# Vision tower block on one core: positions added by matmul, no Newton step, spread order, valid columns only, layer norm in pairs of tiles, expert choice in two parts

## The diff under test

- The position embedding is added by TensorE as one more matmul of the embedding's group (identity times positions), and the embedded tokens leave PSUM by a ScalarE copy instead of a VectorE add.
- The Newton step that refined the reciprocal root of the RMS norm is dropped; the scale goes into the clamp's tanh, which is two ScalarE operations instead of one. VectorE's one product that is left runs after the scan of step 3, not after step 2.
- The first u spread of step 3 for the next octet is issued at the end of an octet instead of in step 0 of the next.
- The products v and ch, and the matmuls that feed v and read ch, cover the 36 tokens of each image and leave out the separator column.
- The first layer norm runs in nine pairs of tiles, three in flight. ScalarE normalises (before: VectorE) and writes the doubled high channels itself; the copies into a staging buffer are gone; the logits of a pair follow in the same loop. The first three pairs are turned to tokens during the last octet.
- The experts are chosen for the first six tiles first, and for the other twelve in pieces between tiles 1 to 5. The first products of tile 0 come before that.
- The first third of the expert weights is loaded and split at the start of the kernel (by VectorE and GpSimd), so the second and third are split during the last two octets.

The core of the diff:

```diff
+            for dst, src in ((first_low, w13_low), (first_tail, w13_tail), (first_rest, w13_rest)):
+                sp.dma_start(dst, src[0]).then_inc(s_raw, 16)
...
-            raw_weights(0)
+            raw_weights(1)
             octet(OCTS - 2, 0, (OCTS - 1) // 2, False)
-            for q in range(1, GRPS):
-                sp.wait_ge(s_wlo, q * PIECES)
-                raw_weights(q)
+            sp.wait_ge(s_wlo, 2 * PIECES)
+            raw_weights(2)
...
+                    nc.tensor.matmul(bank(7 - half, 128, W), w_tok_sb[:, c, half * 128:half * 128 + 128],
+                                     patch_sb[:, par, c, :], start=(c == 0), stop=False)
                     if c == KC - 1:
-                        mm.then_inc(s_emb, 1)
+                        if not after and half == 0:
+                            pe.wait_ge(s_id, 16)
+                            pe.wait_ge(s_setup, 1)
+                        nc.tensor.matmul(images(bank(7 - half, 128, W)), id_sb[:, :],
+                                         pos_sb[:, half, :].unsqueeze(1).to_broadcast([128, OCT, SLOT]), start=False,
+                                         stop=True).then_inc(s_emb, 1)
 
...
-                    mm = nc.tensor.matmul(bank(i, 128, W), spread[rows, q, :], u[rows, par, k * W:(k + 1) * W],
+                    mm = nc.tensor.matmul(images(bank(i, 128, W))[:, :, 1:], spread[rows, q, :],
+                                          images(u[rows, par, k * W:(k + 1) * W])[:, :, 1:],
                                           start=True, stop=True, tile_position=(r * 32, 0))
                 mm.then_inc(s_b, 1)
...
                 pe.wait_ge(s_ch, CREDIT + o * STEPS + m + 1)
                 q, high = m // 2, m % 2
                 for i, (b, r) in enumerate(((4, 3), (5, 0), (5, 1)) if high else ((4, 0), (4, 1), (4, 2))):
-                    mm = nc.tensor.matmul(psum[r * 32:r * 32 + 32, b, 0:W], gather[:, q, :], ch[:, m % 2, i, :],
+                    mm = nc.tensor.matmul(images(psum[r * 32:r * 32 + 32, b, 0:W])[:, :, 1:], gather[:, q, :],
+                                          images(ch[:, m % 2, i, :])[:, :, 1:],
                                           start=False, stop=(q == 3), tile_position=(0, r * 32))
                 mm.then_inc(s_y, 1)
+
+            def to_tokens(b):
+
+                if b < EARLY:
+                    pe.wait_ge(s_v, OCTS * STEPS)
+                else:
+                    pe.wait_ge(s_norm, b - EARLY + 1)
+                pe.wait_ge(s_res, CREDIT + 2 * (((b + 1) * MW - 1) // TOK + 1))
+                for k in range(MT):
+                    cols, off = slice((b * MT + k) * 128, (b * MT + k + 1) * 128), k * D
+                    nc.tensor.transpose(psum[:, b % EARLY, off:off + D0], res_low[:, cols], id_sb[:, :])
+                    mm = nc.tensor.transpose(psum[:, b % EARLY, off + D0:off + D], res_high[0:D1, cols],
+                                             id_sb[0:D1, 0:D1])
+                mm.then_inc(s_rtr, 1)
...
+            def to_channels(b):
+                pe.wait_ge(s_norm, b + 1)
+                if b < EARLY:
+                    pe.wait_ge(s_res, CREDIT + 2 * OCTS)
+                else:
+                    pe.wait_ge(s_hout, CREDIT + 2 * (b - EARLY + 1))
+                for k in range(2 * MT):
+                    mm = nc.tensor.transpose(psum[:, 3 + b % EARLY, k * 128:(k + 1) * 128],
+                                             hn[:, b % EARLY, k % MT, k // MT * 128:(k // MT + 1) * 128], id_sb[:, :])
+                mm.then_inc(s_htr, 1)
...
+            def logits_turned(b):
+                pe.wait_ge(s_lgs, b + 1)
+                for t in range(b * MT, (b + 1) * MT):
+                    mm = nc.tensor.transpose(psum[:, 7, t * EXPERTS:(t + 1) * EXPERTS],
+                                             logits[:, t * 128:(t + 1) * 128], id_sb[0:EXPERTS, 0:EXPERTS])
+                mm.then_inc(s_gl, 1)
...
-                    if m + AHEAD < STEPS or next_states:
+                    if m and (m + AHEAD < STEPS or next_states):
                         pe.wait_ge(s_v, o * STEPS + m + AHEAD)
                         if m + AHEAD == STEPS:
                             pe.wait_ge(s_u, o + 2)
...
+                    if not next_states and m >= STEPS - EARLY:
+                        to_tokens(m - (STEPS - EARLY))
...
+                if next_states:
+                    pe.wait_ge(s_v, (o + 1) * STEPS + AHEAD)
+                    spread_u(1 - par, AHEAD)
                 add_states(o, par, STEPS - 1)
...
+            def tokens(x, par, k):
+                act.wait_ge(s_emb, x * 2 + k + 1)
+                fn(xt[:, par, k, :], psum[:, 7 - k, 0:W], ACT.Copy, s_xt)
 
...
 
-                    act.wait_ge(s_rms, x * 5 + 5)
-                    fn(zr[:, :, :], dl[:, :, :], ACT.Tanh, s_tanh, scale=1.0 / HALF, bias=clamp_bias[:, 0:1])
-                    act.wait_ge(s_tanh, x + 1)
+                    act.wait_ge(s_rms, x + 1)
+                    for k in range(2):
+                        fn(zr[:, k, :], dl[:, k, :], ACT.Tanh, s_tanh, scale=rms_scale[:, k:k + 1],
+                           bias=clamp_bias[:, 0:1])
+                    act.wait_ge(s_tanh, x * 2 + 2)
...
-            octet(OCTS - 2, 0, True, {4: 0})
-            octet(OCTS - 1, 1, False, {3: 1})
...
+            octet(OCTS - 2, 0, True, False, {4: 1})
+            octet(OCTS - 1, 1, False, False, {3: 2})
+
+
+            def norm(b):
+                act.wait_ge(s_nmr, b + 1)
+                for k in range(MT):
+                    own = dict(scale=rstd[:, b, k:k + 1], bias=nmr[:, b, k:k + 1])
+                    fn(hn[:, b % EARLY, k, 0:D0], psum[:, b % EARLY, k * D:k * D + D0], ACT.Identity, None, **own)
+                    i = fn(hn[:, b % EARLY, k, D0:].rearrange("p (c n) -> p c n", c=2),
+                           psum[:, b % EARLY, k * D + D0:(k + 1) * D].unsqueeze(1).to_broadcast([128, 2, D1]),
+                           ACT.Identity, None, **own)
+                i.then_inc(s_norm, 1)
+
+            def leading(b):
+                cols = slice(b * MW, (b + 1) * MW)
+                act.wait_ge(s_htr, b + 1)
+                if b >= EARLY:
+                    act.wait_ge(s_hout, CREDIT + 2 * (b - EARLY + 1))
+                fn(h_hi[:, cols], psum[:, 3 + b % EARLY, 0:MW], ACT.Copy, s_hcopy)
+                fn(tail_hi[:, b % EARLY, :], psum[:, 3 + b % EARLY, MW:2 * MW], ACT.Copy, s_hcopy)
+
+            def logits_out(b):
+                act.wait_ge(s_lg, b + 1)
+                fn(logits[:, b * MW:(b + 1) * MW], psum[0:EXPERTS, 6, 0:MW], ACT.Copy, s_lgs)
...
-            stage_batch(0)
-            split_weights(2)
-            with act.Fori(0, BATCHES - 1) as j:
-                act.wait_ge(s_rtr, CREDIT + (j + 1) * (BT // 2))
-                stage_batch(j + 1)
-                leading(j)
-            leading(BATCHES - 1)
...
+            for b in range(PAIRS):
+                norm(b)
+                if b >= 1:
+                    leading(b - 1)
+                if b >= 2:
+                    logits_out(b - 2)
+            leading(PAIRS - 1)
+            for b in (PAIRS - 2, PAIRS - 1):
+                logits_out(b)
...
-            def batch_rstd(j):
-                pool.wait_ge(s_ln, (j + 1) * (2 * BT + 1))
-                nc.gpsimd.tensor_tensor(rstd[:, :], mv_eps[:, :], minus_half[:, 0:1].to_broadcast([128, BT]),
+            octet(OCTS - 2, 0, True, {5: (6,), 6: (7,), 7: (8,)})
+            octet(OCTS - 1, 1, False, {0: (9, 10), 1: (11,), 4: (12,), 5: (13, 14), 6: (15, 16), 7: (17,)})
...
+            def root(b):
+                pool.wait_ge(s_ln, (b + 1) * (2 * MT + 1))
+                nc.gpsimd.tensor_tensor(rstd[:, b, :], mv_eps[:, b, :], minus_half[:, 0:1].to_broadcast([128, MT]),
                                         ALU.pow).then_inc(s_rstd, 1)
-
-            batch_rstd(0)
-            for i in range(2 * PIECES, 3 * PIECES):
-                weights_rest(i)
-            with pool.Fori(1, BATCHES) as j:
-                batch_rstd(j)
+                pool.wait_ge(s_rstd, b + 1)
+                nc.gpsimd.tensor_tensor(nmr[:, b, :], minus_mean[:, b, :], rstd[:, b, :], ALU.mult).then_inc(s_nmr, 1)
+
+            for b in range(PAIRS):
+                root(b)
...
...
                 if part == 6:
 
                     dve.wait_ge(s_msact, x * 2 + 2)
-                    V.scalar_tensor_tensor(out=rt[:, :], in0=rs[:, :], scalar=-0.5 / D, in1=rs[:, :],
-                                           op0=ALU.mult, op1=ALU.mult).then_inc(s_rms, 1)
-                    dve.wait_ge(s_rms, x * 5 + 1)
-                    V.scalar_tensor_tensor(out=rt[:, :], in0=psum[:, 6, 0:W], scalar=1e-6 * D, in1=rt[:, :],
-                                           op0=ALU.add, op1=ALU.mult).then_inc(s_rms, 1)
-                if part == 4:
-                    dve.wait_ge(s_rms, x * 5 + 2)
-                    V.scalar_tensor_tensor(out=rs[:, :], in0=rt[:, :], scalar=1.5, in1=rs[:, :],
```

(155 more changed lines are left out.)

237 lines of the change are left out of this document (93 added, 144 removed).

## The computation

```python
h = patches @ W + b + pos_emb                       # (64, 36, 192), 768 inputs per patch
# selective scan over the 36 tokens of each image, 16 states per channel
bc = h @ W_bc
B_sel, C_sel = bc[..., :16], bc[..., 16:]
delta = softplus(h @ W_dt @ W_dtp + b_dt)
delta = delta * rsqrt(mean(delta * delta, -1) + 1e-06) * rms_scale
delta = soft_clamp(delta, 0.0001, 10.0)             # center + half_range * tanh(...)
half = 0.5 * delta[..., None] * A
A_bar = (1.0 + half) / (1.0 - half)
Bx = sqrt(delta)[..., None] * B_sel[:, :, None, :] / (1.0 - half) * (0.5 * (h + h_prev))[..., None]
y = sum(C_sel[:, :, None, :] * scan(A_bar, Bx), -1) + D_param * h
h = layernorm(h + y)
# mixture of experts
scores = softmax(h @ gate_w.T)
s = scores + gate_b                                 # 4 groups of 2: best 2 groups, then the best 2 experts
w, idx = scores at the chosen, the chosen
per_expert = swiglu((h @ W1 + B1) * (h @ W3 + B3)) @ W2 + B2
out = layernorm(h + sum over the chosen (w * per_expert) + shared_ffn(h))
```

## Baseline

| What | Value |
|---|---|
| median of three runs | 620.59 us (620.42 to 621.18) |
| the profiled execution, its own time | 619.89 us |
| its span | 618.1 us |
| busy: PE / DVE / ACT / POOL | 494.9 / 500.9 / 292.2 / 182.4 us |
| mean granted TensorE clock | 0.886 |

### One profiled run, no edit

How to read it: one execution, slowest core, us unless ns; L and a number is a source line. 1 busy time by engine, 2 the same in 40 slices (tenths; PEclk the granted TensorE clock), 3 DMA queues, 4 the chain that set the end, 5 groups by cost and what they waited for, 6 DMA issues and landing times.

```text
span 618.1 us, 8609 instructions
## 1 busy us (share of the span) xinstructions
PE 494.9 (80%) x2595; PEld 343.8 (56%) x2595; DVE 500.9 (81%) x937; ACT 292.2 (47%) x536; POOL 182.4 (30%) x193
## 2 busy tenths in 40 slices
PE   7777877777888867786466366969999999999995
PEld 5533333333434423342122033669999999999994
DVE  2457999999999999999989848487777777787783
ACT  1557476565764657646762132423334343343341
POOL 0022453434434344343555641101111111110100
PEclk9887789998789899889567555979999999999998
DMA  6144380823708246093462130000000000000000
GB/s 200 52 119 132 96 215 14 223 75 101 208 12 226 71 97 153 13 211 124 105 147 97 37 103 0 1 1 7 6 13 6 6 13 6 6 13 6 12 8 13
DMA packets 17448, 45.56 MB, mean 74 GB/s; under 512 B 2801, under 2 KB 6993, under 8 KB 17431
## 3 DMA queue, kind: packets, MB, share of 16 engines
q1 hardware_dynamic: 16503, 45.03, 27.5%
q10 hardware_dynamic: 928, 0.33, 0.2%
HBM read 41.76 MB, written 3.59 MB: 73 GB/s over the span
## 4 chain that ended last, share of the span: by engine, by line
PE 49%; DVE 19%; issue 15%; ACT 6%; DMA 5%; POOL 3%; SPq 1%; DVEq 1%; POOLq 0%; ACTq 0%
PE psum L549 22%; PE psum L577 6%; DVE ch L992 6%; DVE h L982 4%; DVE v L964 3%; PE psum L328 3%; DMA abar<-lnd_rows 3%; PE psum L360 2%; PE psum L560 2%; PE psum L400 2%; ACT L609 2%; DMA raw_rest<-in_w_rest_dram 1%; ACT ze L609 1%; DMA patch_sb<-in_patches_dram 1%; PE psum L521 1%
## 5 line engine op out<-in xcount | busy, mean ns | idle before, releaser
L794 POOL TENSOR_TENSOR vsum<-v 128x888 f32<-128x888 f32 x63 | 105.0, 1667 | 184.2 <-DVE h L982 159.6
L982 DVE TENSOR_TENSOR_SCAN h<-abar,vsum 128x888 f32<-128x888 f32 x64 | 135.5, 2117 | 3.7
L609 ACT ACTIVATE abar<-abar,decay_bias 128x288 f32<-128x288 f32 x186 | 85.6, 526 | 64.8 <-DMA abar<-lnd_rows 64.8
L360 PE MATMUL psum<-u,spread 32*128 32x296 f32 x384 | 54.9, 504 | 52.3 <-DVE v L964 49.1
L964 DVE TENSOR_TENSOR v<-psum,b_rows 128x888 f32<-128x888 f32 x64 | 67.9, 1060 | 8.8 <-PE psum L360 8.8
L609 ACT ACTIVATE h<-psum 128x576 f32<-128x576 f32 x54 | 35.2, 651 | 77.7 <-PE psum L549 77.7
L360 PEld LDWEIGHTS psum<-u,spread 32*128 32x128 f32 x384 | 21.6, 201 | 85.9 <-DVE v L964 75.6
L400 PE MATMUL psum<-ch,gather 128*32 128x296 f32 x384 | 51.5, 482 | 21.2 <-DVE ch L992 21.2
L992 DVE TENSOR_TENSOR ch<-h,psum 128x888 f32<-128x888 f32 x64 | 68.3, 1068 | 0.1
L328 PE MATMUL psum<-patch_sb,w_tok_sb 128*128 128x296 f32 x192 | 64.8, 472 | 0.7 <-DMA patch_sb<-in_patches_dram 0.7
L1185 DVE TENSOR_TENSOR prod<-psum,h 128x576 f32<-128x576 f32 x54 | 40.9, 758 | 20.0 <-ACT h L609 20.0
(11 more groups left out here) (199 smaller groups left out, 851.1 us busy)
## 6 DMA issues: line engine op xcount, KB each, us to landing
abar<-lnd_rows SPq DMA_DIRECT2D x62, 444.0 KB, 8.2
patch_sb<-in_patches_dram SPq DMA_DIRECT2D x7, 888.0 KB, 10.9
lnd_rows<-lnd SPq DMA_DIRECT2D x48, 37.0 KB
raw_low<-in_w_low_dram SPq DMA_DIRECT2D x3, 576.0 KB
raw_tail<-in_w_tail_dram SPq DMA_DIRECT2D x3, 576.0 KB
out_dram<-ot SPq DMA_DIRECT2D x18, 96.0 KB, 1.6
raw_rest<-in_w_rest_dram SPq DMA_DIRECT2D x3, 297.0 KB
patch_sb<-in_patches_dram SPq DMA_DIRECT2D x2, 444.0 KB, 5.6
```

What stands on the lines that cost most here:

```text
L360: mm = nc.tensor.matmul(bank(i, 128, W), spread[rows, q, :], u[rows, par, k * W:(k + 1) * W], start=True, stop=True, tile_position=(r * 32 ...
L609: i = nc.scalar.activation(out, in_, f, **kw)
L794: nc.gpsimd.tensor_tensor(vsum[:, m % 2], v[:, m % 2, 0:3 * W], v[:, m % 2, 1:3 * W + 1], ALU.add).then_inc(s_vs, 1)
L982: V.tensor_tensor_scan(f3(h[:, :, :]), f3(abar[:, m % AB]), vsum[:, m % 2], 0.0, ALU.mult, ALU.add).then_inc(s_h, 1)
```

## On the chip

The edit saved 4.0% of the run time.

The changed kernel takes 595.68 us (median of four runs, 595.03 to 596.15) against 620.73 us before (four runs beside it): ratio 0.9595, 95% interval 0.9579 to 0.9612, or 25.1 us less. The profiled execution took 595.03 us, with a span of 593.1 us and a mean granted TensorE clock of 0.900.

What follows compares the result with a forecast made beforehand. VectorE was taken to bound the scan, a chain of waits the layer norm, and nearly full TensorE the experts. Scan 24, layer norm 8 and choice 4 us off 620.6 gave 584.6 us; predicted 584, range 566 to 601.

Steps and rivals of the forecast that it cites:

- Scan: Scan stage, where VectorE sets the pace: near 30 us leaves VectorE, some 6 come back, about 24 us saved.
- some 30 us taken off VectorE: Scan stage: token adds, Newton step, waits for the root and u, and left-out columns together save near 30 us.
- TensorE and ScalarE will hand back some 6: Scan stage: TensorE, with two more matmuls per octet, and ScalarE return some 6 us of the near 30 saved.
- The waits that were to shrink: Scan stage: wait for rs (9.6 us, about half in the loop) mostly goes; wait for u shrinks by about 4.
- The tokens' adds: Scan stage: token adds of six or seven octets move to ScalarE, 14 of 0.46 us, about 6 us saved.
- The Newton step: Scan stage: three VectorE operations of 0.47 us in each octet go, about 11 us saved.
- The columns left out: Scan stage: leaving out 24 of 888 columns takes 0.03 us from each of 128 products, 3.5 us.
- That slower case: Products over separate 36-column runs cost VectorE 34 us more, layer norm gains nothing: about 623 us; chance of slower 0.03.
- Layer norm: From last vsum to the choice, 53 us bounded by a chain of waits: 8 us taken off.
- the transfer of 7.0 us and the splits behind it: Layer norm: a weight transfer of 7 us and its splits stand on the chain; the transfer moves forward.
- GpSimd's weight rests: Layer norm: they still end 8 us behind the last vsum and now hold the first root.
- Choice: Choice to first expert turn, 20 us: a part for six tiles, with two products ahead, saves about 4 us.

## Afterwards

### Why the prediction was right in its direction and its range, and wrong in its parts

The forecast was 584 us (566 to 601); the kernel went from 620.7 to 595.7 us. The change gained 25.1 us where 36 were forecast: the scan stage gave 12.6 us, the layer norm 14.1, the choice 1.0, and the experts lost 2.8. That the range held the time is luck in part, by two errors of opposite sign: with the 8 us that were forecast for the layer norm it would have been about 602 us.

- **The main cause.** Two stages make the gain. VectorE sets the pace of the scan stage, and taking work off it shortened the stage; leaving out the Newton step alone (three operations that refine the reciprocal root of the RMS norm), with nothing else changed, made the kernel before 10.7 us faster (619.8 to 609.1). That is shown by a run. The layer norm is a chain of waits, and it took 14.1 us less by its boundaries in the two traces: 8.0 us at its start (2.9 us from the last product of the scan to the first normalisation, before 10.9) and 6.0 us in the passage (27.9 us, before 34.0). That the new order did this (nine pairs, the first three turned to tokens ahead of the end of the scan, ScalarE normalising, no staging copies) is read from the traces; no run took it apart, and some 2 of the 14.1 us go with TensorE's clock (below).

- **Scan: 24 us forecast, 12.6 measured. The step that failed: of some 30 us taken off VectorE "TensorE and ScalarE will hand back some 6".** The engine that gave back was GpSimd. The product with the reciprocal root was moved behind a scan, the octets grew shorter, and the next octet's u, which waits for ScalarE's exponential, came to GpSimd just when its next sum of v was due. GpSimd took u first, the sum stood behind it, and VectorE waited for that sum for 1.5 us in each octet but the last, 10.6 us in all, a wait that the kernel before did not have. With nothing but these two turned round the kernel took 589.1 us, 6.6 less, and the wait was gone. Besides, VectorE's scans took 139.0 us instead of 135.5: GpSimd's sum of tokens now ran beside the scan of step 1, which took 2.54 to 2.60 us instead of 2.00 in six octets. As an estimate from these rows, 30 less 4 for the tokens' adds (below), 10.6 and 3.5 leaves 12 us, near the 12.6 measured. The waits that were to shrink did: that of v for TensorE went from 8.8 to 2.8 us (4 us forecast), and the 4.4 us of waits for the root inside the loop went altogether.

- **The tokens' adds: 6 us forecast, about 2 by the trace.** In the kernel before, a step with the add of 0.46 us in it was 4.25 us long (152.24 to 156.49) and the next one without it 4.08: the add lay mostly in the gap between the product ch and the next scan, where it cost the path 0.17 us, 14 times. The forecast counted its busy time in full. No run took the adds out alone.

- **The Newton step: well sized.** Eleven us for its three operations were forecast for all octets; alone it measured 10.7. Of these, 1.8 us came ahead of the first scan, and the change did not keep them: its first scan starts at 42.10 us, before at 42.22. The weights loaded and split at the start, which alone delayed the first scan of the kernel before by 1.4 us, account for most of that. The columns left out gave about 3.0 us of busy time where 3.5 were forecast (v from 1060 to 1038 ns, ch from 1068 to 1044), so the products over separate runs of 36 columns, the way in which it might have ended slower, cost nothing. (That slower case adds up to 627 us by its own terms, 584.6 and 34 and 8, and not to the 623 that were given.)

- **Layer norm: 8 us forecast, 14.1 measured, for the wrong reason.** The forecast rested on the transfer of 7.0 us and the splits behind it that stood on the chain that ended last, and on GpSimd's weight rests that would hold the first root. With the transfer and the splits taken off the chain and nothing else changed, the kernel before took 620.4 us against 619.8: its layer norm was only 1.5 us shorter, since next to that chain ran another one, through the statistics, the root and the normalisation, while the time up to the first scan was 1.4 us longer. The rests did not hold the root: two scans and two products follow the last sum of v, and the rests were done at 339.65 us, just before VectorE's statistics, for which the root waited until 339.82. What is left to have paid is the early start and the pairs, with ScalarE's part in them; whether they would have paid as much with the transfer still in the stage, no run shows. The forecast gave nine pairs 3.3 to 4 us each behind a late root, and they took 3.1 us each (27.9 over nine) behind an early one. Some 2 of the 14.1 us came with TensorE's clock: the stage ran at a mean granted clock of 0.72, before at 0.58. In two runs that left the layer norm of the changed kernel as it was, it took 33.0 us at 0.59 and 33.3 at 0.56, and in a third 29.3 at 0.77. At a clock like that of the kernel before (44.9 us) the new order gains about 12 us. What set the clock in this stage stays open.

- **Choice: 4 us forecast, 1.0 measured, and 2.8 lost behind it.** (In three runs that left this part as it was, the choice took 17.6 us instead of 18.95, a gain of 2.3; the loss behind it was the same.) The forecast saw that two products of tile 0 come ahead of the ranks, but took them as free. VectorE waited 2.5 and 0.8 us for TensorE's hidden products in front of them, TensorE then ran out of work for 6.8 us, and when it came back, it worked for six us at a granted clock of 0.63: the first hidden product of 15 matmuls took 4.19 us instead of 2.65. With the choice ahead of these products the kernel took 589.6 us, 6.1 less, and the tiles started at a clock of 1.00.

### What to carry to other kernels

A link on the chain that ended last is worth at most the distance to the next chain: look what else ends just before it and try the link alone before building on it. When the busiest engine is relieved, look at the in-order engines that feed it: an operation that waits for a late input blocks one behind it that is ready, so the one that is ready goes first. And where a stage of full TensorE work follows, do the short serial work so that TensorE has something to do right up to it.

### What the runs showed of the hardware

A scan of VectorE with two inputs in SBUF and a GpSimd operation that reads SBUF do not run side by side. The scan takes 2.00 us alone; with the sum of tokens on GpSimd from 121.95 to 123.12 us, a scan that started at 122.45 took 2.54 us and so ended 1.87 us after GpSimd was done; with u right in front of it, 2.96. With the sum of tokens moved away it took 2.00 again. The other way round, a sum of 1.67 us on GpSimd took up to 3.37 us. The Trainium skill says this in "SBUF — State Buffer", section "Who interferes with whom": a VectorE instruction with two SBUF inputs contends with a GpSimd instruction that reads SBUF, since its second input comes through the read interface that the two share, and the sharing is an exclusive lock. The trace agrees: the scan ended 1.87 us after GpSimd's operation, nearly a scan's length, and the sum of 3.37 us, which came second, ended 1.47 us after the scan did.

The weight of TensorE's clock, which goes between 1.2 and 2.4 GHz, was new too. The first six us of expert work were done at a mean granted clock of 0.63 after 6.8 us without work, and at 1.00 where TensorE's last idle stretch ahead of them was 0.5 us; the first 15 matmuls ended 5.3 and 3.3 us after the turn. And the same layer norm took from 29.3 us at 0.77 to 33.3 us at 0.56.
